# Input loads of the first stage: from SyncE's queue to GpSimd's

### What is the reference?

```python
def reference(x, Wq, Wk, Wv, Wo, W1, b1, W2, b2, ...):
    initial, remaining = x[:, :256], x[:, 256:]
    comp = relu(initial @ W1 + b1) @ W2 + b2
    comp = comp.reshape(B, 64, 4, D).mean(axis=2)
    remaining_out = cross_attn(remaining, comp, Wq, Wk, Wv, Wo)   # 16 heads of 16, 64 keys
    initial_out = causal_self_attn(initial, Wq, Wk, Wv, Wo)       # 16 heads of 16, 256 keys
    x = layernorm(x + concat([initial_out, remaining_out], axis=1))
    x = layernorm(x + moe_top1(x))             # 8 experts, 256 -> 512 -> 256
    x = layernorm(x + causal_attention(x, R))
    return layernorm(x + spikes(relu(x @ W_fc.T) ** 2 @ W_proj.T))
```

### What does the change do?

`block_load` and `rows_load` move from SyncE's program to GpSimd's. GpSimd issues blocks 0 and 1 ahead of its first two splits, and from then on, at the head of each of its steps n, the loads whose slot is below n. The slots are those of before. SyncE keeps the transpositions and `weights_load`. Buffers, sizes, waits and all other work are the same.

```diff
@@ block.sync
-                def block_load(K):
-                    need(sp, xh_done, K - 1)
-                    need(sp, xl_done, K - 1)
-                    sp.dma_start(raw[K % 2][:, :, :], dr["xT"][:, :, K * 256:K * 256 + 256]).then_inc(xt_in[K % 2], 16)
-                def rows_load(G):
-                    need(sp, r_done, 4 * (G - 1))
-                    sp.dma_start(rows_in[G % 2][:, :, :], dr["x"][G * 512:G * 512 + 512, :].rearrange("(j p) d -> p j d", p=P)
-                                 ).then_inc(rows_got[G % 2], 16)
...
-                split_slot = {split_at(n): n for n in range(UNITS)}
-                loads = [(split_slot.get(K - 2, -1 - BLOCKS + K) + 1, block_load, K) for K in range(B * BLOCKS)]
-                loads += [(unit_of(4 * (G - 2) + 3) + 3 if G > 1 else -4, rows_load, G) for G in range(B * GROUPS)]
-                loads += [(9 * i + 4, weights_load, i) for i in range(EXPERTS)]
+                loads = [(9 * i + 4, weights_load, i) for i in range(EXPERTS)]
                 loads.sort(key=lambda entry: entry[0])
@@ block.gpsimd
+                def block_load(K):
+                    need(pool, xh_done, K - 1)
+                    need(pool, xl_done, K - 1)
+                    pool.dma_start(raw[K % 2][:, :, :], dr["xT"][:, :, K * 256:K * 256 + 256]).then_inc(xt_in[K % 2], 16)
+                def rows_load(G):
+                    need(pool, r_done, 4 * (G - 1))
+                    pool.dma_start(rows_in[G % 2][:, :, :], dr["x"][G * 512:G * 512 + 512, :].rearrange("(j p) d -> p j d", p=P)
+                                 ).then_inc(rows_got[G % 2], 16)
+                split_slot = {split_at(n): n for n in range(UNITS)}
+                loads = [(split_slot.get(K - 2, -1 - BLOCKS + K) + 1, block_load, K) for K in range(2, B * BLOCKS)]
+                loads += [(unit_of(4 * (G - 2) + 3) + 3 if G > 1 else -4, rows_load, G) for G in range(B * GROUPS)]
+                loads.sort(key=lambda entry: entry[0])
+                def loads_till(n):
+                    while loads and loads[0][0] < n:
+                        _, load, i = loads.pop(0)
+                        load(i)
+                block_load(0)
+                block_load(1)
                 split_x(0)
                 split_x(1)
                 for n in range(0, UNITS + 8):
+                    loads_till(n)
                     job = job_at(n - 1)
```

### What did one profiled run look like?

How to read it: one execution, slowest core, us unless ns; L and a number is a source line. 1 busy time by engine, 2 the same in 40 slices (tenths; PEclk the granted TensorE clock), 3 DMA queues, 4 the chain that set the end, 5 groups by cost and what they waited for, 6 DMA issues and landing times.

```text
span 1717.6 us, 37091 instructions
## 1 busy us (share of the span) xinstructions
PE 1538.2 (90%) x14226; PEld 1386.4 (81%) x14226; DVE 1218.8 (71%) x2440; ACT 922.5 (54%) x1530; POOL 578.7 (34%) x681
## 2 busy tenths in 40 slices
PE   3999999999953999996799998999989999899985
PEld 2898898898943999996688887888878888788874
DVE  3799898897956888885556666666566665666655
ACT  3565666665625666663545545565355553555533
POOL 0266566664762444444112022220222102221021
PEclk8899999998976999998899999999999999999997
DMA  4687998977846555552123331233312333122340
GB/s 121 123 159 143 167 162 169 162 152 145 157 90 198 166 158 166 165 166 64 23 59 70 73 64 32 64 67 70 64 45 58 70 59 76 40 53 46 59 76 25
DMA packets 376526, 172.88 MB, mean 101 GB/s; under 512 B 321182, under 2 KB 364831, under 8 KB 376224
## 3 DMA queue, kind: packets, MB, share of 16 engines
q1 hardware_dynamic: 366944, 145.24, 41.1%
q0 software_dynamic: 9408, 25.27, 4.5%
HBM read 65.21 MB, written 29.44 MB: 55 GB/s over the span
## 4 chain that ended last, share of the span: by engine, by line
PE 44%; DVE 3%; issue 2%; ACT 1%; POOL 1%; DVEq 0%; ACTq 0%; POOLq 0%
PE c_ps_t L1929 4%; PE c_ps_t L1934 4%; PE c_ps_t L1930 3%; PE c_ps_s L90 3%; PE c_ps_s L92 3%; PE c_ps_s L91 3%; PE c_ps_o L1876 3%; PE c_ps_o L1877 3%; PE c_ps_o L1880 3%; PE c_ps_m L1948 2%; PE c_ps_m L1951 2%; PE c_ps_m L1947 2%; PE c_ps_o L1947 2%; PE c_ps_o L1951 2%; PE c_ps_o L1948 2%
## 5 line engine op out<-in xcount | busy, mean ns | idle before, releaser
L1749 ACT ACTIVATE c_prob<-c_ps_s,c_nmax 128x128 f32<-128x128 f32 (+7 forms) x64 | 74.5, 1164 | 202.8 <-DVE c_nmax L2018 202.8
L2094 DVE TENSOR_TENSOR c_hl<-c_sq,c_hh 128x512 fp32r<-128x512 f32 x128 | 88.3, 690 | 79.8 <-ACT c_hh L1789 79.8
L501 ACT ACTIVATE a_prob<-a_ps_s 128x1024 f32<-128x1024 f32 x80 | 82.1, 1026 | 109.4 <-PE a_ps_s L683 109.4
L1876 PE MATMUL c_ps_o<-c_vh,c_pth 128*128 128x256 f16 x544 | 123.8, 275 | 14.7 <-issue 9.8
L1696 POOL TENSOR_TENSOR c_ve<-c_mv,g_eps 128x1 f32<-128x1 f32 x64 | 27.5, 430 | 295.8 <-DVE c_mv L2088 295.8
L1713 POOL TENSOR_TENSOR c_fve<-c_fmv,g_eps 128x4 f32<-128x4 f32 x16 | 5.1, 317 | 361.1 <-DVE c_fmv L2067 361.1
L90 PE MATMUL c_ps_s<-c_xh,c_eh 128*128 128x512 f32 (+3 forms) x320 | 121.1, 378 | 2.7 <-DVE c_el L2034 1.5
L1877 PE MATMUL c_ps_o<-c_vl,c_pth 128*128 128x256 f16 x544 | 123.6, 275 | 0.0
L2018 DVE TENSOR_REDUCE c_nmax<-c_ps_s 128x1 f32<-128x128 f32 (+7 forms) x64 | 81.8, 1286 | 56.8 <-PE c_ps_s L1866 56.8
L1470 POOL DMA_INDIRECT x<-b_x,b_ids x78 | 78.6, 1007 | 115.5 <-DVE b_x L1433 100.6
L92 PE MATMUL c_ps_s<-c_xh,c_el 128*128 128x512 f32 (+3 forms) x320 | 117.1, 366 | 0.0
(11 more groups left out here) (336 smaller groups left out, 5439.2 us busy)
## 6 DMA issues: line engine op xcount, KB each, us to landing
b_w<-in_mw1b_dram SPq DMA_DIRECT2D x39, 514.0 KB, 3.3
b_xin<-routed SPq DMA_DIRECT2D x39, 258.0 KB, 3.0
a_raw<-in_xT_dram SPq DMA_DIRECT2D x32, 256.0 KB, 3.4
a_rows<-in_x_dram SPq DMA_DIRECT2D x16, 512.0 KB, 4.5
c_x<-x SPq DMA_DIRECT2D x16, 512.0 KB, 4.2
out_dram<-c_r POOLq DMA_DIRECT2D x16, 512.0 KB, 3.4
raw_w<-in_mw_dram SPq DMA_DIRECT2D x8, 512.0 KB, 5.1
routed<-t_pad SPq DMA_DIRECT2D x9, 258.0 KB, 2.8
```

The source lines that it names most:

```text
L1876: pe.matmul(out, pth[u % 2][:, at + t, :], vh[:, t, :], start=t == 0, stop=False)
```

### How fast was the old version?

| | before |
|---|---|
| median of 3 executions | 1725.15 us (1720.95 to 1734.59) |
| profiled execution | 1719.68 us, span 1717.6 us |
| PE busy | 1538.2 us, 90% |
| PEld busy | 1386.4 us, 81% |
| DVE busy | 1218.8 us, 71% |
| ACT busy | 922.5 us, 54% |
| POOL busy | 578.7 us, 34% |
| DMA queue q1 (hardware), share of 16 engines | 41.1% |
| DMA queue q0 (software), share of 16 engines | 4.5% |

### What happened to the run time?

The kernel now needs 0.57% more time.

| | before | after |
|---|---|---|
| median of 20 executions | 1723.43 us (1713.08 to 1734.59) | 1733.92 us (1723.91 to 1747.13) |
| profiled execution | 1719.68 us, span 1717.6 us | 1735.09 us, span 1733.2 us |

Ratio 1.0057, 95% interval 1.0036 to 1.0079: slower by about 10 us. (Two corrections to the description above: the first stage has 80 units, 20 for each batch, and not 88 and 22; and on GpSimd the busy time does count the issue of a DMA: 729 instructions after, 681 before, 48 more.)

What follows compares the result with a forecast made beforehand. TensorE was taken to bound the first stage, busy 115.63 of 120 us. On 1725 us the terms were -1 (SyncE's issues), +3 (GpSimd's issues) and +1 (later first block), +3 us in all: 1728 us, range 1715 to 1744.

Steps and rivals of the forecast that it cites:

- the likeliest case: Whole kernel: time within 1% of before, chance 0.74; faster by over 1% had 0.07, slower by over 1% 0.19.
- -1 us for SyncE: First stage: 48 issues leave SyncE, so TensorE waits less for transposed probabilities; at most 6 us gained, 1 us counted.
- +3 us for GpSimd's issues: First stage: 16 groups, one exposed 0.8 us issue each, a quarter reaching TensorE through late normalised rows; 3 us lost.
- +1 us for the later start: Start of the first stage: the first block, issued by GpSimd, may come 1 us later.
- TensorE's clock: First stage, settled stretch of 120 us: granted clock read as 0.99, with no change of it in the sum.
- 39 us of issues: GpSimd, first stage: 48 issues of 0.81 us, spread over some 450 us, most falling into its idle time.
- The strongest way to a slower end: First stage: issues stretch beside busy VectorE; rows and block loads, 1.6 us per group, reach TensorE fully: 26 us, 1751 us.

Runs made afterwards that it cites:

- second set: The changed kernel itself, unaltered, measured again beside further executions of the kernel before: ratio 1.0073 (1.0046 to 1.0101).

### Why the time came out as forecast, and why the loss was larger

The forecast was 1728 us, between 1715 and 1744, with no change above 1% as the likeliest case. The median after was 1733.92 us and the ratio 1.0057 (1.0036 to 1.0079; 1.0073 in a second set): the time lay inside the range and within 1% of before. Both held by their width, not by the sum. The sum inside the forecast was -1 us for SyncE, +3 us for GpSimd's issues and +1 us for the later start, +3 us in all, and about 10 us were measured. Two steps failed: the -1 us, which had the wrong sign, and TensorE's clock, which had no term.

**The main cause.** As far as the runs reach, the loss has three parts. The move of the issues with its late start costs about 2 us. The input's traffic costs about 2 us more when GpSimd issues the loads than when SyncE does, with TensorE waiting longer for the DMA transpositions of the probabilities. And 4.6 us, half of the loss, are matmul work done at half clock, by the traces in the first stage; what brings it is open.

The first two parts rest on four kernels that form a square. With the loads on SyncE, cutting their data to a few bytes from block 2 and row group 2 on (the stage then computes on what lies in the buffers) gave a ratio of 0.9979 to the kernel before: the traffic is worth 0.21%, 3.6 us. With the loads on GpSimd the same cut gave 0.9994, against 1.0057 and 1.0073 with full data: the traffic is worth 0.63 to 0.79%, 11 to 14 us. The difference is 7 to 10 us. It is not a sharp number: with the two ratios of the changed kernel weighted by their intervals (1.0063) it is 0.48%, and the three intervals involved add up in squares to 0.41%, so it only just stands clear of zero; and most of it is clock, as shown below.

In the traces TensorE waited for transposed probabilities 11.2 us (8.0 + 3.2) and 8.3 us (6.2 + 2.1) in the changed kernel, 7.0 us (3.4 + 3.0 + 0.6) in the kernel before, 2.8 and 4.0 us in the two without the traffic, and the longest single wait was 2.1 and 2.3 us against 0.8 us before. These waits point the same way, but they grew by only 4.2 and 1.3 us.

Why the traffic costs more from GpSimd is argued and not shown. By the DMA records, a load that SyncE issues travels in packets of 1024 bytes, 53 to 56 ns each at the mean of a whole execution; one that GpSimd issues in packets of 4096 bytes, 198 ns. A packet of a transposition has 256 bytes and takes 25 ns. (Between 60 and 530 us alone the means are 57, 220 and 27 ns.) The page shows the same trade: 17,152 packets fewer in q1, 4,864 more in q0. The Trainium skill, page "DMA: Bandwidth & Descriptors", section "SWDGE vs HWDGE vs iDMA", says that the queues fed by GpSimd and by the hardware are different ones inside each DMA engine and that the engine goes round between them; its section "Queues, rings and completion order" says that it does so packet by packet. That would fit the rows: a transposition issued after a load on GpSimd shares the engines with it. No run here shows the order of single packets, or that a packet of the page is one record of the trace, and that the packets' size is to blame was not tried. Nor does the square part the queue from the moment of issue, which moved too: at the place shown at unit 12 the rows load went out 0.7 us ahead of the first transposition before, and 0.2 us behind it after.

**The clock's share.** In every kernel the span of an execution rises by about 0.43 us for each microsecond that its granted clock says was spent at half clock (twice one less the clock, times the span). So each kernel's mean difference from the kernel before can be split into more or less half-clock time and a rest at an equal clock. Against 84 executions of the kernel before, 166.0 us of each at half clock:

| kernel | ratio | half-clock time, us | at an equal clock, us |
|---|---|---|---|
| changed | 1.0057 | +10.6 | +4.5 |
| changed, second set | 1.0073 | +7.6 | +4.4 |
| changed, rows one step later | 1.0121 | +27.7 | +5.2 |
| changed, traffic left out | 0.9994 | -3.6 | -0.5 |
| before, traffic left out | 0.9979 | +3.9 | -2.7 |
| before, and 48 loads of many 8-byte rows on GpSimd | 1.0033 | +11.3 | +2.1 |
| before, and 48 loads of one 8-byte row on GpSimd | 1.0017 | +2.5 | +1.9 |

The standard errors are 2 to 5 us in the third column and 0.4 to 0.8 us in the last. The ratios compare executions on one chip, the last two columns go across chips; the kernel before by itself lies between -4.7 and +6.2 us, and between -1.5 and +0.8 us, on the four chips that ran it. Three readings follow.

- The 10.6 us of half-clock time in the changed kernel (standard error 3) are worth 4.6 us, and the other 4.5 us lie beside it. So about half of the loss is matmul work done at 1.2 GHz.
- At an equal clock the traffic costs 5.0 us when GpSimd issues it (4.5 + 0.5) and 2.7 us when SyncE does. The 2.3 us between them have a standard error of 0.9 us, before the chips' scatter is counted. The move of the issues with the late start costs 2.2 us (2.7 - 0.5).
- Issuing the rows loads one step later did not add to the loss at an equal clock. What it added is half-clock time, 20 us more than in the changed kernel measured beside it.

The clock records of the traces say in which stage this time lies. From the first to the last `pth` transposition the kernel before took 446.2 us, the changed one 460.6 and 459.1, and the one with the rows a step later 471.6, while all that comes behind took 1229 to 1234 us in each. Inside that stretch TensorE ran at half clock for 39.9 us, 61.7 and 63.6, and 95.7 us; it was idle for 21.5 us, 28.3 and 26.2, and 26.6 us.

In the changed kernel's trace some half-clock stretches follow the new waits: from 231.4 us on TensorE waited 1.17 us for `pth`, and matmuls from 234.7 to 237.1 us took half as long again (0.42 us for 0.28 us). Others do not: the longest, of 10 us, stand at the fourth unit of a batch, in two batches of each trace of the changed kernel and in one batch of the kernel before. What brings the extra half clock is therefore not shown. The new waits may; that a kernel with the traffic left on SyncE and 48 small loads added has as much of it (+11.3 us) suggests that the moved traffic is not needed for it.

**Point by point.**

- The forecast put the gain on SyncE's side at 6 us at most and counted 1 us. This step failed, in its sign. It asked only what the loads' issues cost the transpositions on SyncE, and TensorE's 6 to 7 us of waits were indeed little to win from. It did not ask what loads do to the transpositions once GpSimd issues them. In place of -1 us stand +2.3 us at an equal clock, and 0.48% (8 us, uncertain by 7) in whole times.
- TensorE's clock was taken as given, 0.99 in the stretch read. In that stretch it was 0.93 after, and over whole executions the extra half-clock time is worth +4.6 us, where nothing was put.
- The forecast took 39 us of issues on GpSimd to fall mostly into its idle time. This held. The issues took 0.73 to 0.88 us (the store of the last stage had taken 0.80 to 0.85), and GpSimd's wait for the moments fell from 99.7 to 84.2 us. With the traffic left out in both kernels, the move to GpSimd with its late start costs 0.9994 less 0.9979, 0.15% or 2.6 us (2.2 us at an equal clock), where +3 and +1 us were put; the interval of the 2.6 us reaches from below zero to 9 us, so the agreement is not strong. Added alone to the kernel before, 48 issues of one 8-byte row gave 1.0017 (0.9987 to 1.0046). TensorE's waits for the normalised rows between 60 and 530 us were 4.0 us and became 4.7 us.
- The first block was to come 1 us later. GpSimd's first issue starts at 18.21 us where SyncE's had started at 17.58 us; the first transposition of probabilities came 1.4 us later in one trace and 0.6 us in the other (38.4 against 37.8 us).
- The strongest way to a slower end was that the issues stretch beside a busy VectorE. They did not: none took over 0.88 us. The Trainium skill, page "SBUF — State Buffer", section "SBUF: two separate sides", warns that VectorE in a two-port mode keeps GpSimd from writing descriptors. No run here shows that case, though VectorE was busy 103 of 120 us in the stretch from 170 us.

**What stays open.** Why the half-clock time differs from kernel to kernel is the largest open end, as it makes half of the loss of the changed kernel and nearly all that one step in the rows loads added. Each half of the move alone costs nothing measurable in whole time: blocks on GpSimd, with the start of before kept for the rows loads, 1.0004 (0.9971 to 1.0038), rows alone 0.9972 (0.9932 to 1.0011). Together they cost 0.6 to 0.7%. That block and rows loads leave back to back looked like the reason. Issuing the rows one step later was to test it, but it left three such pairs in turned order, and the time came out at 1.0121 (1.0087 to 1.0155); so it neither supports that reason nor settles it. The 48 loads of many 8-byte rows (1.0033) and of one row each (1.0017) differ in half-clock time and hardly at an equal clock (2.1 and 1.9 us).

### What carries over to other kernels?

When a load leaves a queue, ask what its data will now run beside, and not only whose issue time is freed. Price a move of loads by two cuts, the issues kept and the data taken away, once in each queue; on a kernel whose executions scatter by 1%, that square says more than any single variant, though here it was still not sharp. And a loss under 1% in a kernel bound by TensorE should be split into time at an equal clock and time at half clock before a mechanism is made of it: here the split halved the loss that a mechanism had to explain, and it took away a difference that looked like one between two orders of loads (1.0073 and 1.0121, but 4.4 and 5.2 us at an equal clock).

### What was not expected?

- The same loads travel in packets four times as large (4096 against 1024 bytes) when GpSimd issues them, and rows loads take longer to land, 5.6 against 4.5 us, while block loads do not (3.3 against 3.4 us).
- A shift of one step in the issue of 14 loads moved the kernel from 1.0073 to 1.0121 of the time before, measured on the same chip, nearly all of it as TensorE time at half clock.
- With the blocks on GpSimd and the rows on SyncE, two rows loads went out at the very start beside block 0, and block 0 was taken up 3.6 us later (24.25 against 20.69 us); in the kernel before, the waits of the loads of blocks 2 and 3, which stood ahead of them on SyncE, had kept them apart.
